# Attention operands stacked by three accumulating 32-row products from the bfloat16 parts, without row copies

## Chip, cores and metric

The kernel runs on one core of a Trainium2 chip. The metric is the time of one execution on the device in microseconds (us).

## What is computed

Eight samples of 512 tokens with 128 features go through four transformer layers with adaptive layer norms. The layers' attentions and feed-forward parts differ; the change is in the attentions of the third layer (a2) and the fourth (a3). Both are softmax attentions over q, k and v, a2 with 16 heads of width 8 and a causal mask, a3 with 8 heads of width 16 and values 128 wide. Cut to these:

```python
def _L2_attn_ref(x, w_qkv, b_qkv, w_out, b_out):
    qkv = x @ w_qkv + b_qkv
    q, k, v = jnp.split(qkv, 3, axis=-1)           # 16 heads of width 8
    attn = jnp.einsum('bhqd,bhkd->bhqk', q, k) * scale
    attn = jax.nn.softmax(jnp.where(causal[None, None], attn, -jnp.inf), axis=-1)
    out = jnp.einsum('bhqk,bhkd->bhqd', attn, v)
    return out.transpose(0, 2, 1, 3).reshape(B, T, C) @ w_out + b_out

def _L3_attn_ref(x, Wq, bq, Wk, bk, Wv, bv, gamma, beta):
    q = (xn @ Wq + bq).reshape(B, S, H, dk).transpose(0, 2, 1, 3)   # 8 heads of width 16
    k = (xn @ Wk + bk).reshape(B, S, H, dk).transpose(0, 2, 1, 3)
    v = (xn @ Wv + bv).reshape(B, S, H, D).transpose(0, 2, 1, 3)
    p = jax.nn.softmax(jnp.einsum('bhsd,bhtd->bhst', q, k) / jnp.sqrt(dk), axis=-1)
    att = jnp.einsum('bhst,bhtd->bhsd', p, v)
    return att.reshape(S, B, D, H).sum(axis=-1).reshape(B, S, D)
```

## The kernel before

**Two threads.** The layers are two threads of work: x, ln1, a0, ln2, f0, ln3, a1, ln4, f1 (layers 0 and 1) and ln5, a2, ln6, f2, ln7, ln8, a3, ln9, f3 (layers 2 and 3). First the first thread runs alone for sample 0; then seven loop passes run the second thread for sample i beside the first for sample i+1 ("the other thread" below, seen from a2 and a3); at the end the second thread runs alone for the last sample. Passes of a2 begin at 260.2, 685.3 and so on, some 423 us apart; the last part begins at about 3226 us.

**Order.** Each engine has one program, merged when the kernel is built. Every piece of a stage yields a place on a common axis, `when(stage, phase)`; `STAGES` gives each stage a length and a number of phases, both threads are scaled to the longer one (`WHOLE`), and `interleave` takes from the two threads what comes first. `STEP` and `LOOP` set the places of the steps of an attention's loop.

**The attention's prologue.** q and k leave TensorE's banks with a bias into `sq2` and `rstd2` (VectorE: L1432, L1434 in a2; L1670, L1672 in a3). Each is split into three bfloat16 parts (`att_parts_dve`): casts L1183, L1184 and subtractions L1187, L1188, with the third part only cast. Each part is 128 rows (features) by 512 tokens. For every group g of 32 rows, the three parts' rows are copied one below the other into a 96-row operand `part_rows[which][g]` (which: 0 for q, 1 for k): by ScalarE for two parts of q (`att_rows_act`, L1176, 8 copies per attention), by VectorE for the third of q and all of k (L1191 and L1192, 4 and 12 copies per attention).

**The stacks.** From these, TensorE makes 16 stacks per attention (`att_pe`): one product with a constant 0/1 table `stack_rows` of 96 rows repeats the parts of a head in eight terms, so that one product of two stacks sums all pairs of parts that matter. In a2 a stack is two products of 64 columns in the two column halves of one bank (L1218, 32 products); in a3 one of 128 columns (L1222, 16 products). They go into banks 3 to 6 in turn, q, k, q, k; ScalarE casts q out of banks 3 and 5 (L1299), VectorE k out of banks 4 and 6 (L1350), and each bank is released by its own cast (`att_stA`, `att_stD`):

```python
elif e >= 4:
    evicted = ("att_stA", "att_stD")[which]
    pe.wait_ge(sem(evicted), at(it, evicted, 8 * a + s - 1))
```

**Behind it.** The S products (L1281, in banks 3 and 4), their maxima on VectorE (L1360 in a2, L1363 in a3), the second S product with the maximum taken off (L1235, L1239), exp on ScalarE (L1310) and the product with v (L1256), in 32 or 64 overlapped steps.

**The other thread there.** Beside a2's prologue: ln1's end on VectorE (L398, L400, which writes `hp`), a0's products on TensorE (L437 to L443) and its feature maps on VectorE (L477 to L488). Beside a3's: a1, with scans on VectorE (L868), L884 to L901, L906 to L910, and products L713, L740 and L741 on TensorE.

**Start.** Constants are loaded, among them `stack_const` (512 KB), and cast on VectorE (L2176).

## Time and profile before

| | before |
|---|---|
| median of three runs | 3553.68 us (3551.16 to 3556.25) |
| profiled execution | 3553.5 us |
| its span | 3551.7 us |
| TensorE busy (products) | 2610.0 us, 73% |
| VectorE busy | 2020.7 us, 57% |
| ScalarE busy | 1245.4 us, 35% |
| GpSimd busy | 147.0 us, 4% |
| granted TensorE clock, mean | 0.761 |

In the profile PE is TensorE's products, PEld its loads of weights, DVE VectorE, ACT ScalarE, POOL GpSimd. A row in order of time begins with the start in us from the span's start and the duration of the whole row; "x4" is four instructions in one row; what stands in brackets is the idle time ahead and who ended it. L with a number is a line of the kernel. The granted clock is a share of full speed, 2.4 GHz.

### The profile page before, as it was taken

Reading aid. Unit: us, or ns where it says so; the run is one execution under the profiler, and the core shown is the slowest. Engines: PE = TensorE matmul, PEld = TensorE weight load, DVE = VectorE, ACT = ScalarE, POOL = GpSimd, SP = SyncE. Lnnn points to the kernel's source line nnn. Section 1 sums busy time; section 2 is a strip of 40 time slices with the busy share of each in tenths; the row PEclk is TensorE's granted clock in tenths of the full one; section 3 lists DMA queues with packets and bytes.
Section 4 is the critical chain, followed back from the end, with each engine's and each line's share of the span. In section 5 each row is a group of like instructions: output and inputs, shape, how many; then the busy total and the mean of one; then the engine's idle time right before and its main releaser. Section 6 shows DMA issues by size and latency. Waiting matters only on the chain.

```text
span 3551.7 us, 46628 instructions
## 1 busy us (share of the span) xinstructions
PE 2610.0 (73%) x14292; PEld 1291.9 (36%) x14346; DVE 2020.7 (57%) x5081; ACT 1245.4 (35%) x2472; POOL 147.0 (4%) x516
## 2 busy tenths in 40 slices
PE   3667877678676886778776787768877688676776
PEld 2442433324333343424334243332433334342223
DVE  3346475564756557564665647565475655756463
ACT  0223333433333424333332434343333332433332
POOL 0001000010000100001000100001000020000100
PEclk7667778778786887777876778876778778777786
DMA  4000000000000000000000000000000000000000
GB/s 157 0 4 1 13 1 1 7 1 13 1 1 7 1 12 1 1 7 13 1 1 7 1 13 0 1 7 1 12 1 1 4 1 12 1 1 4 12 1 3
DMA packets 19454, 29.22 MB, mean 8 GB/s; under 512 B 3366, under 2 KB 13555, under 8 KB 18676
## 3 DMA queue, kind: packets, MB, share of 16 engines
q1 hardware_dynamic: 19188, 25.96, 2.1%
q8 instruction: 132, 2.16, 0.3%
q14 instruction: 134, 1.10, 0.1%
HBM read 23.86 MB, written 2.10 MB: 7 GB/s over the span
## 4 chain that ended last, share of the span: by engine, by line
PE 51%; DVE 27%; issue 11%; ACT 8%; another core or an unknown queue 1%; SPq 1%; DVEq 1%; DMA 0%; ACTq 0%
PE bank L1256 7%; PE bank L1281 4%; PE bank L1235 2%; PE bank L372 2%; PE bank L1239 2%; PE bank L566 2%; DVE bank L1360 2%; DVE sq L398 2%; DVE small L1363 1%; PE bank L582 1%; PE bank L1064 1%; PE bank L1471 1%; PE bank L542 1%; PE bank L376 1%
## 5 line engine op out<-in xcount | busy, mean ns | idle before, releaser
L1310 ACT ACTIVATE wide<-bank 128x512 f32<-128x512 f32 (+3 forms) x768 | 335.0, 489 | 583.4 <-PE bank L1239 581.9
L1256 PE MATMUL bank<-wide 128*64 128x512 f32 (+3 forms) x1536 | 380.1, 584 | 13.2 <-issue 13.2
L1360 DVE CUSTOM_DVE_ANT_0 bank<-bank,const 128x128 f32<-128x128 f32 (+3 forms) x512 | 248.6, 507 | 225.2 <-PE bank L1281 210.9
L1281 PE MATMUL bank<-tiles 128*128 128x512 bf16 (+4 forms) x730 | 247.3, 403 | 164.6 <-DVE small L1360 78.8
L1333 POOL TENSOR_SCALAR_AFFINE_SELECT wide<-wide 128x128 f32<-128x128 f32 x512 | 146.8, 295 | 3174.3 <-ACT wide L1310 3168.7
L1363 DVE TENSOR_REDUCE small<-bank 128x1 f32<-128x512 f32 x256 | 165.7, 685 | 122.4 <-PE bank L1281 67.3
L1235 PE MATMUL bank<-tiles 128*128 128x512 bf16 (+4 forms) x760 | 196.5, 372 | 30.2 <-ACT wide L1310 25.8
L1281 PEld LDWEIGHTS bank<-tiles 64*128 64x128 bf16 (+1 forms) x768 | 63.8, 100 | 390.1 <-DVE small L1360 169.4
L1222 PE MATMUL bank<-wide,stack_rows 96*128 96x512 bf16 x128 | 57.1, 613 | 132.3 <-ACT wide L1176 86.3
L398 DVE TENSOR_TENSOR sq<-bank,rstd 128x256 f32<-128x256 f32 x144 | 60.5, 420 | 151.7 <-ACT rstd L391 150.6
L1319 ACT ACTIVATE max_rows<-bank 128x512 bf16<-128x512 f32 x96 | 57.6, 600 | 248.5 <-PE bank L1266 248.5
L1239 PE MATMUL bank<-max_rows,minus_max 32*128 32x512 bf16 (+3 forms) x768 | 140.4, 362 | 0.0
L1256 PEld LDWEIGHTS bank<-wide 128*64 128x64 f32 x1536 | 87.2, 149 | 95.9 <-issue 73.8
L1299 ACT ACTIVATE tiles<-bank 128x512 bf16<-128x512 f32 x128 | 74.9, 597 | 118.5 <-PE bank L1222 66.9
L1594 DVE SCALAR_TENSOR_TENSOR wide<-wide,bank 128x512 f32<-128x512 f32 x64 | 43.9, 686 | 120.5 <-ACT wide L1546 118.7
L1235 PEld LDWEIGHTS bank<-tiles 64*128 64x128 bf16 (+1 forms) x768 | 58.7, 99 | 132.2 <-ACT wide L1310 79.3
L1350 DVE CAST tiles<-bank 128x512 bf16<-128x512 f32 x128 | 82.7, 686 | 39.1 <-PE bank L1218 24.8
L1176 ACT ACTIVATE wide<-tiles 32x512 bf16<-32x512 bf16 x128 | 80.4, 628 | 60.2 <-DVE tiles L1184 58.7
L376 PE MATMUL bank<-sq,const 128*128 128x256 f32 x288 | 89.9, 440 | 11.3 <-ACT sq L383 10.3
L1546 ACT ACTIVATE wide<-bank 128x512 f32<-128x512 f32 x64 | 37.4, 596 | 170.9 <-PE bank L1476 170.8
L383 ACT ACTIVATE sq<-bank 128x256 f32<-128x256 f32 x144 | 51.0, 383 | 129.9 <-PE bank L372 122.8
L372 PE MATMUL bank<-X,const 128*128 128x256 f32 x224 | 76.2, 471 | 19.9 <-DVE X L1442 13.1
(476 smaller groups left out, 5020.6 us busy)
## 6 DMA issues: line engine op xcount, KB each, us to landing
wide<-in_L_ffn_attention_mask SPq DMA_DIRECT2D x8, 1024.0 KB, 5.2
f<-in_L_ffn_f SPq DMA_DIRECT2D x1, 2048.0 KB
f<-in_f_down SPq DMA_DIRECT2D x1, 2048.0 KB
x_tok<-in_L_attn_x SPq DMA_DIRECT2D x8, 256.0 KB, 3.5
out<-tiles SPq DMA_DIRECT2D x8, 256.0 KB, 2.8
tiles<-in_f_raw SPq DMA_DIRECT2D x1, 1728.0 KB
wide<-in_wmod SPq DMA_DIRECT2D x1, 1536.0 KB
const<-in_const SPq DMA_DIRECT2D x1, 933.5 KB
```

The lines of the kernel that those rows point to most:

```text
L372: nc.tensor.matmul(b[v], k("center"), src[:, half_of(v)], start=True, stop=True).then_inc(sem(f"ln_mean{th}"), 1)
L376: nc.tensor.matmul(b[2 + v], mean_m, s[:, half_of(v)], start=True, stop=True).then_inc(sem(f"ln_var{th}"), 1)
L398: nc.vector.tensor_tensor(s[:, half_of(v)], b[v], r[:, half_of(v)], ALU.mult).then_inc(sem(own), 1)
L1235: nc.tensor.matmul(ps[T_BANK[half]][:, o:T], k_stack[s][r, 128 * j:128 * j + 128], q_stack[s][r, o:T], start=True, stop=False, tile_positi ...
L1239: nc.tensor.matmul(ps[T_BANK[half]][:, o:T], minus_max[r, :], max_rows[r, p % 2, o:T], start=False, stop=True, tile_position=(r.start, 0), ...
L1256: nc.tensor.matmul(ps[7][64 * half:64 * half + 64, o:T], values[:, c:c + 64], exps[:, (2 * v + half) % 8, o:T], start=v % (steps // 2) == ...
L1281: nc.tensor.matmul(ps[S_BANK[half]][:, 0:L], q_stack[s][r, 128 * i:128 * i + 128], k_stack[s][r, 0:L], start=True, stop=True, tile_positio ...
L1310: nc.scalar.activation(exps[:, e % 8, o:T], ps[T_BANK[half]][:, o:T], ACT.Exp).then_inc(sem("att_exp"), 1)
L1333: nc.gpsimd.affine_select(exps[:, e % 8, o:o + 128], exps[:, e % 8, o:o + 128], [[1, 128]], ALU.is_ge, 0.0, base=0, channel_multiplier=-1) ...
L1350: nc.vector.tensor_copy(k_stack[s], ps[3 + (2 * s + 1) % 4][:]).then_inc(sem("att_stD"), 1)
L1360: nc.vector.tensor_tensor_reduce(ps[S_BANK[half]][:, 0:L], ps[S_BANK[half]][:, 0:L], k("causal")[:, T - L:T], 1.0, -3.0e38, ALU.add, ALU.m ...
L1363: nc.vector.tensor_reduce(top, ps[S_BANK[half]][:], AX.X, ALU.max).then_inc(sem("att_max"), 1)
```

## The change

The parts' rows are no longer copied. A stack is now three products, one for each part, that accumulate in a bank. Each reads 32 rows of a part where they are, at one of four row groups of the array (0, 32, 64, 96), with its own 32 rows of a wider constant table. In a2 a step b makes two stacks of q (banks 3 and 4), then two of k (banks 5 and 6), four products to a round and three rounds to a pair of stacks: 96 products. In a3 a step makes two of q and two of k at once, one row group and one bank each: 48 products. A step waits until both casts of the step before have left a pair's banks (in a2 ScalarE's for q, VectorE's for k; in a3 both for all). `LOOP` goes from 16 to 14, a2 and a3 are two steps shorter in `STAGES`, and the parts are placed closer together; the table `stack_const` is three times as large (1536 KB), and `to_gather` and the raw table lie in other tiles.

```diff
-          [("ln5", 6, 5), ("a2", 106, 106), ("ln6", 6, 5), ("f2", 52, 52), ("ln7", 6, 5), ("ln8", 6, 5), ("a3", 92, 92), ("ln9", 6, 5), ("f3", 62, 62)])
+          [("ln5", 6, 5), ("a2", 104, 104), ("ln6", 6, 5), ("f2", 52, 52), ("ln7", 6, 5), ("ln8", 6, 5), ("a3", 90, 90), ("ln9", 6, 5), ("f3", 62, 62)])
...
-        stack_rows = sb("stack_rows", [128, 2, T], BF16)
+        stack_rows = sb("stack_rows", [128, 3, 2, T], BF16)
...
-        LAG, LOOP = 7, 16
+        LAG, LOOP = 7, 14
...
-        def att_rows_act(act, it, a, stage):
-            for j in range(2):
-                yield when(stage, 4.5 + 2.5 * j)
-                act.wait_ge(sem("att_parts"), at(it, "att_parts", 3 * a + j + 1))
-                for g in range(4):
-                    i = nc.scalar.activation(part_rows[0][g][32 * j:32 * j + 32], q_part[j][32 * g:32 * g + 32], ACT.Copy)
-            i.then_inc(sem("att_rowsA"), 1)
...
             for j in range(3):
-                yield when(stage, 3.5 + 2.5 * j)
+                yield when(stage, 3.5 + 1.75 * j)
                 nc.vector.tensor_copy(q_part[j], qf)
                 nc.vector.tensor_copy(k_part[j], kf).then_inc(sem("att_parts"), 1)
...
-                for g in range(4):
-                    if j == 2:
-                        nc.vector.tensor_copy(part_rows[0][g][32 * j:32 * j + 32], q_part[j][32 * g:32 * g + 32])
-                    i = nc.vector.tensor_copy(part_rows[1][g][32 * j:32 * j + 32], k_part[j][32 * g:32 * g + 32])
...
+        def stacks_of(width, which, b):
+            if width == 8:
+                return (b, 4 + b)
+            c, x = b // 2, (b + which) % 2
+            return (2 * x + c, 4 + 2 * x + c)
...
+            def stacked(which, b, j):
+                for e, s in enumerate(stacks_of(width, which, b)):
+                    o = ps[3 + 2 * which + e]
+                    if causal:
+                        for half in range(2):
+                            g = s // 4 + 2 * half
+                            r, c = slice(32 * g, 32 * g + 32), 256 * which + 64 * (s % 4)
+                            i = nc.tensor.matmul(o[64 * half:64 * half + 64, :], stack_rows[r, j, 0, c:c + 64], parts[which][j][r],
+                                                 start=(j == 0), stop=(j == 2), skip_group_check=True, tile_position=(r.start, 64 * half))
+                    else:
+                        r, c = slice(32 * (s // 2), 32 * (s // 2) + 32), 256 * which + 128 * (s % 2)
+                        i = nc.tensor.matmul(o[:], stack_rows[r, j, 1, c:c + 128], parts[which][j][r],
+                                             start=(j == 0), stop=(j == 2), skip_group_check=True, tile_position=(r.start, 0))
+                    if j == 2:
+                        i.then_inc(sem("att_stack"), 1)
+
+            for b in range(4):
+                yield when(stage, 9.5 + 1.1 * b)
+                if b == 0:
+                    pe.wait_ge(sem("att_parts"), at(it, "att_parts", 3 * a + 3))
                 if causal:
+                    for which in range(2):
+                        if b >= 1:
+                            evicted = ("att_stA", "att_stD")[which]
+                            pe.wait_ge(sem(evicted), at(it, evicted, 8 * a + 2 * b))
+                        for j in range(3):
+                            stacked(which, b, j)
                 else:
+                    if b >= 1:
+                        pe.wait_ge(sem("att_stA"), at(it, "att_stA", 8 * a + 2 * b))
+                        pe.wait_ge(sem("att_stD"), at(it, "att_stD", 8 * a + 2 * b))
+                    for j in range(3):
+                        for which in range(2):
+                            stacked(which, b, j)
...
-                act.wait_ge(sem("att_stack"), at(it, "att_stack", 16 * a + 2 * s + 1))
-                nc.scalar.activation(q_stack[s], ps[3 + 2 * s % 4][:], ACT.Copy).then_inc(sem("att_stA"), 1)
+            for b in range(4):
+                yield when(stage, 10 + 1.1 * b)
+                for e, s in enumerate(stacks_of(width, 0, b)):
+                    act.wait_ge(sem("att_stack"), at(it, "att_stack", 16 * a + 4 * b + e + 1))
+                    nc.scalar.activation(q_stack[s], ps[3 + e][:], ACT.Copy).then_inc(sem("att_stA"), 1)
...
+                for e, s in enumerate(stacks_of(width, 1, b)):
+                    dve.wait_ge(sem("att_stack"), at(it, "att_stack", 16 * a + 4 * b + e + 3))
+                    nc.vector.tensor_copy(k_stack[s], ps[5 + e][:]).then_inc(sem("att_stD"), 1)
```

Since the merge goes by places, instructions move. Line numbers of the changed kernel differ: stacks L1207 (a2) and L1211 (a3), casts L1309 and L1360, S products L1291, a2's maxima L1370, a0's feature maps from L479, a1's products L742 and L743.

The first place is TensorE in a3, the last stacks and what follows. Before:

```order
L1214 REGISTER_ALU
L1222 MATMUL bank3<-wide2,stack_rows 128x512 [waits att_stA]
L1222 MATMUL bank4<-wide2,stack_rows 128x512 [waits att_stD]
L1214 REGISTER_ALU
L1222 MATMUL bank5<-wide2,stack_rows 128x512 [waits att_stA]
L1222 MATMUL bank6<-wide2,stack_rows 128x512 [waits att_stD]
L1272 REGISTER_ALU
L1281 MATMUL bank4<-tiles2 128x512 [waits att_stD,att_stA]
L1281 MATMUL bank3<-tiles2 128x512
L735 REGISTER_ALU
L740 MATMUL bank0<-tiles 128x64 [waits a1_vector]
```

The same place on TensorE in the changed kernel, from the end of the last step's third round:

```order
L1211 MATMUL bank5<-tiles2,stack_rows 128x512
L1211 MATMUL bank6<-tiles2,stack_rows 128x512
L1282 REGISTER_ALU
L1291 MATMUL bank4<-tiles2 128x512 [waits att_stD,att_stA]
L1291 MATMUL bank3<-tiles2 128x512
L1287 REGISTER_ALU
L1291 MATMUL bank4<-tiles2 128x512 [waits att_max]
L1287 REGISTER_ALU
L1291 MATMUL bank3<-tiles2 128x512 [waits att_max]
L737 REGISTER_ALU
L742 MATMUL bank0<-tiles 128x64 [waits a1_vector]
```

The single waits for each bank are gone (a step waits once, at its head), and two S products that wait for maxima stand between the first S pair and the other thread's block of L740 (now L742).

The second place is VectorE in a2, from the last casts of the stacks to the first maxima. Before:

```order
L1350 CAST tiles2<-bank4 128x512 [waits att_stack]
L1349 REGISTER_ALU
L1350 CAST tiles2<-bank6 128x512 [waits att_stack]
L477 TENSOR_SCALAR tiles<-bank0,vecs 128x512 [waits a0_eq]
L478 REGISTER_ALU
L479 SCALAR_TENSOR_TENSOR tiles<-tiles 128x512 [waits vector1]
L480 REGISTER_ALU
L481 ISA [waits vector1]
L485 TENSOR_SCALAR tiles<-bank1 128x256 [waits a0_v,a0_ek]
L487 REGISTER_ALU
L485 TENSOR_SCALAR tiles<-bank2 128x256 [waits vector1]
```

The same place on VectorE in the changed kernel:

```order
L1360 CAST tiles2<-bank5 128x512 [waits att_stack]
L1359 REGISTER_ALU
L1360 CAST tiles2<-bank6 128x512 [waits att_stack]
L1365 ISA
L1370 ISA bank4,small2<-bank4,const 128x128 [waits att_s]
L1370 ISA small2 128x1
L1365 REGISTER_ALU
L1370 ISA bank3,small2<-bank3,const 128x128 [waits att_s]
L1370 ISA small2 128x1
L479 TENSOR_SCALAR tiles<-bank0,vecs 128x512 [waits a0_eq]
L480 REGISTER_ALU
```

The first two maxima (bank 4 and bank 3) are now ahead of the other thread's L477 (now L479), and the casts are from banks 5 and 6.

The third place is VectorE in a3, ahead of the parts. Before:

```order
L1670 TENSOR_SCALAR sq2<-bank3,vecs 128x512 [waits a3_q,ln_h2]
L1672 TENSOR_SCALAR rstd2<-bank4,vecs 128x512 [waits a3_k]
L1673 REGISTER_ALU
L865 ISA [waits vector2]
L868 SCALAR_TENSOR_TENSOR wide1<-const,wide1 128x128 [waits a1_scalar]
L868 SCALAR_TENSOR_TENSOR wide1<-const,wide1 128x128 x3
L870 REGISTER_ALU
L871 COPY shifted<-wide1 128x4x127 [waits vector1]
```

The same place on VectorE in the changed kernel:

```order
L870 SCALAR_TENSOR_TENSOR wide1<-const,wide1 128x128 [waits a1_scalar]
L870 SCALAR_TENSOR_TENSOR wide1<-const,wide1 128x128 x3
L872 REGISTER_ALU
L873 COPY shifted<-wide1 128x4x127 [waits vector1]
L874 REGISTER_ALU
L875 REGISTER_ALU [waits vector1]
L876 TENSOR_TENSOR tiles<-wide1 128x512 [waits a1_vector]
L877 REGISTER_ALU
L1678 TENSOR_SCALAR sq2<-bank3,vecs 128x512 [waits a3_q,a1_vector]
L1680 TENSOR_SCALAR rstd2<-bank4,vecs 128x512 [waits a3_k]
```

The other thread's scans (L868, now L870) are now ahead of q and k (L1670 and L1672, now L1678 and L1680).

## Rows read from the trace of the kernel before

**Rows 1.** The page, chain that ended last: shares of the span by engine.
```profile
PE 51%; DVE 27%; issue 11%; ACT 8%; another core or an unknown queue 1%; SPq 1%; DVEq 1%; DMA 0%; ACTq 0%
```

**Rows 2.** Start: a stretch of the loads (time, busy by engine, clock, DMA, GB/s), a cast.
```profile
5.00:35.00 30.00, 0.00 (x0) 0.00 (x0) 0.00 (x0) 0.00 (x0) 0.00 (x0) 1.00 1.04 384
...
41.50 0.69 DVE L2176 CAST stack_rows<-tiles 128x1024 bf16<-128x1024 f32 x1
```

**Rows 3.** Groups of instructions by line and form, whole span: busy, mean ns, idle before.
```profile
L1350 DVE CAST tiles<-bank 128x512 bf16<-128x512 f32 x128 | 82.7, 686 | 39.1 <-PE bank L1218 24.8 <-PE bank L1222 12.4
...
L1299 ACT ACTIVATE tiles<-bank 128x512 bf16<-128x512 f32 x128 | 74.9, 597 | 118.5 <-PE bank L1222 66.9 <-PE bank L1218 51.5
...
L1222 PE MATMUL bank<-wide,stack_rows 96*128 96x512 bf16 x128 | 57.1, 613 | 132.3 <-ACT wide L1176 86.3 <-DVE tiles L1350 37.4 <-DVE wide L1192 8.6
...
L1192 DVE COPY wide<-tiles 32x512 bf16<-32x512 bf16 x192 | 53.9, 281 | 1.8
...
L1191 DVE COPY wide<-tiles 32x512 bf16<-32x512 bf16 x64 | 18.3, 286 | 1.2
```

**Rows 4.** VectorE in order of time, a2 of the first pass: start, us, instruction.
```profile
264.50 1.16 DVE L1192 COPY wide<-tiles 32x512 bf16<-32x512 bf16 x4
...
267.80 1.18 DVE L1192 COPY wide<-tiles 32x512 bf16<-32x512 bf16 x4
...
270.23 0.41 DVE L400 TENSOR_SCALAR hp<-sq,mod_now 128x256 f32<-128x256 f32 x1
...
276.08 4.88 DVE L1350 CAST tiles<-bank 128x512 bf16<-128x512 f32 x8 [2.61 <-PE bank L1218]
...
281.22 0.75 DVE L477 TENSOR_SCALAR tiles<-bank,vecs 128x512 f32<-128x512 f32 x1 [0.27 <-ACT tiles L460]
...
284.80 0.30 DVE L1360 CUSTOM_DVE_ANT_0 bank<-bank,const 128x128 f32<-128x128 f32 x1 [0.29 <-DVE tiles L488]
```

**Rows 5.** TensorE in order of time, the same stretch.
```profile
270.69 2.08 PE L437 MATMUL bank<-hp,wq 128*128 128x512 f32 x2 [6.33 <-DVE hp L400]
...
275.41 4.81 PE L1218 MATMUL bank<-wide,stack_rows 96*64 96x512 bf16 x32
281.10 0.23 PE L1281 MATMUL bank<-tiles 64*128 64x128 bf16 x2 [0.88 <-DVE tiles L1350]
```

**Rows 6.** TensorE in order of time: first stack products of a2; a pair of row groups.
```profile
275.41 0.84 PE L1218 MATMUL bank<-wide,stack_rows 96*64 96x512 bf16 x6
...
548.85 0.39 PE L1239 MATMUL bank<-max_rows,minus_max 32*128 32x512 bf16 x2
```

**Rows 7.** VectorE in order of time, a3 of the first pass.
```profile
489.44 0.75 DVE L1670 TENSOR_SCALAR sq<-bank,vecs 128x512 f32<-128x512 f32 x1 [1.29 <-PE bank L1629]
...
510.31 2.09 DVE L1350 CAST tiles<-bank 128x512 bf16<-128x512 f32 x3
...
518.10 0.42 DVE L906 TENSOR_TENSOR tiles<-tiles 128x256 f32<-128x256 f32 x1 [0.84 <-ACT tiles L825]
...
522.87 1.29 DVE L1363 TENSOR_REDUCE small<-bank 128x1 f32<-128x512 f32 x2
```

**Rows 8.** TensorE in order of time, the same stretch.
```profile
503.40 2.31 PE L1222 MATMUL bank<-wide,stack_rows 96*128 96x512 bf16 x5 [12.33 <-ACT wide L1176]
511.06 1.46 PE L1222 MATMUL bank<-wide,stack_rows 96*128 96x512 bf16 x3 [5.34 <-DVE tiles L1350]
...
519.59 0.68 PE L740 MATMUL bank<-tiles 64*128 64x64 f32 x2 [1.59 <-DVE tiles L907]
...
525.81 0.61 PE L1281 MATMUL bank<-tiles 128*128 128x512 bf16 x1
```

**Rows 9.** One stretch of a3: us, busy by engine, granted clock, DMA.
```profile
503.00:511.00 8.00, 2.31 (x5) 0.54 (x5) 7.39 (x18) 2.14 (x4) 0.00 (x0) 0.50 0.00 0
```

**Rows 10.** TensorE in order of time: stacks of a2 and a3 in the last part.
```profile
3238.52 6.33 PE L1218 MATMUL bank<-wide,stack_rows 96*64 96x512 bf16 x32 [8.62 <-DVE wide L1192]
...
3415.88 6.36 PE L1222 MATMUL bank<-wide,stack_rows 96*128 96x512 bf16 x16 [8.56 <-DVE wide L1192]
```

More of the change, by code:

```diff
@@ L72, in constant_table @@
     return np.concatenate([np.asarray(v, dtype=np.float32) for v in parts.values()], axis=1), at
+PRODUCTS = ((0, 0, 1, 1, 0, 2, 1, 2), (0, 1, 0, 1, 2, 0, 2, 1))
 def stack_table():
     p = np.arange(128)[:, None]
-    products = (np.array([0, 0, 1, 1, 0, 2, 1, 2]), np.array([0, 1, 0, 1, 2, 0, 2, 1]))
     cols = []
-    for width in (HD4, D16):
-        c = np.arange(8 * width)[None, :]
-        term, dim = c // width, c % width
-        for which in range(2):
-            for member in range(32 // width):
-                cols.append((p % 32 == width * member + dim) & (products[which][term] == p // 32))
+    for part in range(3):
+        for width in (HD4, D16):
+            c = np.arange(8 * width)[None, :]
+            term, dim = c // width, c % width
+            for which in range(2):
+                for member in range(32 // width):
+                    cols.append((p % 32 == width * member + dim) & (np.array(PRODUCTS[which])[term] == part))
     return np.concatenate(cols, axis=1).astype(np.float32)
@@ L1132, in build @@
         k_part = [bf_view(u[10])[:, 0, :], bf_view(u[10])[:, 1, :], bf_view(u[11])[:, 0, :]]
+        parts = (q_part, k_part)
         q_stack = [bf_view(u[p // 2])[:, p % 2, :] for p in range(8)]
@@ L1137, in build @@
         oT, sums = u[8], u[10]
-        rows_bf = wide2[:, 0:4].rearrange("p a b -> p (a b)").bitcast(BF16).rearrange("p (n t) -> p n t", t=T)
-        part_rows = [[rows_bf[0:96, 4 * which + g, :] for g in range(4)] for which in range(2)]
         nmax, nrest = [small2[:, 0:8], small2[:, 8:16]], small2[:, 16:24]
         spread_o = wide2[0:64, 0:2].rearrange("p a b -> p (a b)")
-        LAG, LOOP = 7, 16
+        LAG, LOOP = 7, 14
         S_BANK, T_BANK = (3, 4), (5, 6)
@@ new lines, in att_pe @@
+            for b in range(4):
+                yield when(stage, 9.5 + 1.1 * b)
+                if b == 0:
+                    pe.wait_ge(sem("att_parts"), at(it, "att_parts", 3 * a + 3))
+                if causal:
+                    for which in range(2):
[4 more added lines that the diff above has]
+                            stacked(which, b, j)
+                else:
+                    if b >= 1:
+                        pe.wait_ge(sem("att_stA"), at(it, "att_stA", 8 * a + 2 * b))
+                        pe.wait_ge(sem("att_stD"), at(it, "att_stD", 8 * a + 2 * b))
+                    for j in range(3):
+                        for which in range(2):
+                            stacked(which, b, j)
@@ L1425, in a2_act @@
             att_ones_act(act, it, 4, k("head8")).then_inc(sem("a2_ones"), 1)
-            yield from att_rows_act(act, it, 0, "a2")
             yield from att_act(act, it, 8, 0, "a2")
@@ L1659, in a3_act @@
             att_ones_act(act, it, 2, k("head16")).then_inc(sem("a3_ones"), 1)
-            yield from att_rows_act(act, it, 1, "a3")
             yield from att_act(act, it, 16, 1, "a3")
@@ L2073, in second_dve @@
             assert seen["vector2"] == STEPS["vector2"], seen
-        loads = [(const[:], d["const"]), (raw_stack, d["stack_const"].rearrange("p (n c) -> p n c", n=2)), (raw_earlier, d["earlier"]),
+        loads = [(const[:], d["const"]), (raw_stack, d["stack_const"].rearrange("p (j n c) -> p j n c", j=3, n=2)), (raw_earlier, d["earlier"]),
                  (raw_spreads, d["spread"])]
```

37 lines of the change are left out of this document (6 added, 31 removed).

## The prediction

> **What bounds the kernel now.** I read the chain of waits first [rows 1]: TensorE holds 51% of it, VectorE 27%, ScalarE 8%. No single engine is the bound, so a removed instruction counts only where it stands on that chain. The change touches three places, which I then read in order of time: the start, the prologue of the causal attention (a2) and that of the full one (a3). The loop runs both seven times beside the other thread, and once more they run without it: eight of each.
>
> The profiled run took 3553.5 us, 1.8 more than its span and 0.2 less than the median of three (3553.68); I count from 3553.5. A measurement of this kernel can tell about 0.2% from no change, that is 7.1 us: "same" is 3546.6 to 3560.8.
>
> **Start: +4.1 us.** Loads keep the DMA engines full at 384 GB/s [rows 2]. The stack constant grows from 512 to 1536 KB; 1.05 MB more at that rate is 2.7 us. VectorE's cast of it took 0.69 us for 1024 columns, in a run of casts without gaps that follows the loads [rows 2]; 3072 columns add twice that, 1.4 us. Both are on the path.
>
> **Copies: what goes.** VectorE loses 16 copies per attention, (53.9 + 18.3)/16 = 4.5 us [rows 3]; were all 72 us of them on the path, the kernel would take 3481. ScalarE loses its 8 copies. The largest wait of the stacks is put down to these: 86.3 us of TensorE's idle time ahead of L1222 [rows 3]. It is no gain by itself, since VectorE is late next, as a3 will show.
>
> **a2 in the loop.** Between the second and third parts VectorE makes hp for the other thread, up to 270.64 [rows 4]. Ahead of that stand two sets of four copies, 1.16 and 1.18 us [rows 4]; without them hp comes 2.3 us earlier. TensorE first takes the other thread's L437 block on hp, from 270.69, and begins the stacks at 275.41 [rows 5]; that block does not shrink, so they begin at 273.1. The other eight copies ran beside that block: worth nothing.
> Now the stacks. Before, each of four banks was released singly, products ran beside the casts out of other banks, and from the first product to the first S product (L1281) it took 281.10 - 275.41 = 5.7 us [rows 5]; VectorE's eight casts, 4.88 us without a gap [rows 4], set it. Now a pair of banks is filled by three accumulating rounds, and its next fill waits until both casts are out. One cycle of the k pair:
> - three rounds. The nearest row is three pairs of column tiles, one behind the other: 0.84 us, 0.22 for each further pair [rows 6]. Two products in row groups 0 and 64, into two banks, took 0.39 together [rows 6], about what one such pair takes. So two groups run at once, and I take four at the price of a pair: 0.84. The other bound, four one by one, is rival 4.
> - two casts: eight took 4.88 and one takes 0.69 [rows 3, 4], so 0.60 between starts and 1.29 for two.
> - two hand-overs: the last cast ended at 280.96 and S began at 281.10 [rows 4, 5], 0.14 at most for one; I take 0.1 for both.
>
> That is 2.23 us. The q pair isn't later: ScalarE's cast is 597 ns against 686 [rows 3]. With q's first rounds ahead, 273.1 + 2 x 0.84 + 0.05 + 1.29 + 3 x 2.23 = 282.8, and S at 282.9 against 281.10: +1.8. Something comes back: the first two maxima (L1360) now stand ahead of the L477 block, which ran from 281.22 and let the first maximum begin only at 284.80 [rows 4]. The next S products come early, but that block of 3.6 us still has to run; I give 0.4 for it. Per pass +1.4, over seven **+10**.
>
> **a3 in the loop.** VectorE runs one line here: q and k, after 1.29 us of waiting for TensorE at 489.44, the parts with their copies, a block of the other thread, and only then the k casts from 510.31 [rows 7]. TensorE began the stacks at 503.40 and stood for VectorE up to 511.06 [rows 8]. The new order puts the other thread's scan ahead of q and k, which fills the 1.29, and 4.4 of copies go: the first k cast moves from 510.31 to 504.6. But then come three whole cycles. The granted clock was 0.50 from 503 to 511 [rows 9], that is the lower level, 1.2 GHz. At 2.4 GHz a cycle is 2.23 and the last cast ends at 504.6 + 1.29 + 3 x 2.23 = 512.6; at 1.2 GHz the rounds take 1.7, a cycle 3.1, and it ends at 515.2. Before, it ended at 518.10 - 0.84 = 517.26 [rows 7]: a gain of 2.1 to 4.7 us.
> Most of it is given back behind. Before, TensorE did the first S pair, then the other thread's L740/L741 block from 519.59, and the second S pair at 525.81 [rows 8]. Now the second S pair stands ahead of that block. It waits for the maxima of the first, and these stand behind L906 to L910 on VectorE: 4.8 us from L906 at 518.10 to the first maximum at 522.87 [rows 7]. With L906 0.84 behind the last cast, at 513.4 to 516.0, both maxima are out 4.8 + 1.3 later, and the block starts at 519.6 to 522.2 and ends 6.2 later, at 525.8 to 528.4. The second S pair is then done, about 1 us moved ahead. Between a gain of 4.7 (nothing given back) and a loss of 2.6 (the block alone decides) I take -0.5, near the loss's side since the chain runs through VectorE and that block: over seven passes **-3.5**.
>
> **The two without the other thread: -1.2.** Nothing hides the copies there, so each loses 4.5. The stacks took 6.33 and 6.36 us [rows 10], and S came about 1 later: 7.4. By the same cycles a2 needs 9.8 at 2.4 GHz and 14 at 1.2, a3 9 and 12.3. The mean, 11.3, is 3.9 more than 7.4: a gain of 0.6 each.
>
> **Sum:** 3553.5 + 4.1 + 10 - 3.5 - 1.2 = 3562.9, so **3563 us**, 0.3% slower. Beside this the merge, by slightly shorter stages (338 steps for 342), shifts single instructions in the stretches f0, f1 and f2. No row prices that; I bound it by 2 us a pass either way, the size of the terms above.
>
> **One bank, two row groups.** a2's rounds write one bank from groups 0 and 64, into different partitions. No row has that: the pairs that share a bank in [rows 6] read the same rows. The Trainium skill (TensorEngine Tiling (Array Packing), Restrictions and Gotchas) says that different row tiles write different banks and cannot be in one bank at the same time. No row here shows it; by that rule the time would be rival 2's, without it the sum's.
>
> **The rivals.**
> 1. *Faster.* VectorE has 72 us less to do, and a3's prologue is on the chain. If the clock rises in its denser stacks, and the S pairs rather than the L740 block set what follows, 3.5 us of the 4.7 stay; and if a2's longer stacks are covered by the L477 block, which must run before later maxima anyway, they cost 0: 3553.5 + 4.1 - 7 x 3.5 - 1.2 = 3532. Against it: the wait for both casts of a pair, and the order behind S. It decides where a3's first S pair comes before about 515.
> 2. *Row groups of one bank take turns.* a2 has six turns a set instead of three, 3 x 0.22 = 0.65 more, four sets in line: 2.6 us more on each of eight: 3563 + 21 = 3584. For it: the case is in no row. Against it: the pairs of column tiles write disjoint partitions of one bank, and run at once [rows 6].
> 3. *The wait ahead of the L740 block decides.* The second S pair waits for VectorE's L906 to L910 and the maxima, and all that the other thread has on TensorE stands behind it. If the block alone sets the pass, a3 costs 2.2 instead of gaining 0.5: 3563 + 7 x 2.7 = 3582. It decides if the block starts after about 521.8 in the first pass's frame; that needs the lower clock in the stacks, which the row of 0.50 speaks for.
> 4. *No groups at once.* A set of twelve takes 12 x 0.22 + 0.2 = 2.8 instead of 0.84. a2: eight sets in a row on TensorE, 22 us instead of 9.8, +12; a3: three cycles of 2 more, +6: 8 x 18 = +144, 3707. Against it: the pair in groups 0 and 64 [rows 6].
>
> **Chances.** Forecast 0.42 (its own range 3550 to 3575), rival 1 0.28, rival 2 0.10, rival 3 0.14, rival 4 0.04, none of these 0.02. Faster by over 0.2%: 0.27 of rival 1, 0.04 of the forecast, in all 0.31. Same: 0.18 of the forecast, 0.01 of rival 1 and 0.01, in all 0.20. Slower: 0.20 of the forecast, rivals 2 to 4 and 0.01, in all 0.49. The range leaves out rival 4, the far side of rival 1 and what lies beyond rivals 2 and 3 where they meet or the order adds to them: 3526 to 3593.
>
> **What would show it.** Right: the start's work ends 4 us later; from pass start to hp in a2 is 2.3 us less; stack products start four at a time a few ns apart, twelve in about 0.84 us at 2.4 GHz; a2's S begins 9 to 10 us after its first stack product; a3's k casts begin 5.6 us earlier from k and then go in pairs with gaps of 0.9 to 1.8 us; TensorE waits for maxima ahead of the L740 block. Wrong: a set of twelve over 1.3 us at 2.4 GHz (rivals 2, 4); a2's S not later in its pass (rival 1); or a pass changed by over 3 us though these steps are as said, which would put the cause into the order of the other stretches.

## The result

The changed kernel took **3582.33 us** (median of 5 runs, 3578.17 to 3610.38) against 3553.68 (5 runs, 3550.97 to 3560.75): ratio **1.0105**, 95% interval 1.0071 to 1.014, so slower by an interval clear of 1 (the two medians alone are 28.7 us, 0.8%, apart). The profiled run is the slowest of the five, 3610.38 us with a span of 3608.5, so a second profile of the same kernel (run e1_again below, span 3578.6) stands beside it where lengths of stretches are compared.

The page of the first profile shows the busy time of each engine and its share of the chain that ended last. VectorE has 67 us less to do than before and ScalarE 84, and TensorE has 57 more; on the chain [rows 1] VectorE's share fell from 27% to 24% and TensorE's rose from 51% to 54%.

```profile
PE 2666.9 (74%) x15114; PEld 1324.6 (37%) x15114; DVE 1953.3 (54%) x4825; ACT 1161.2 (32%) x2344; POOL 149.0 (4%) x516
...
PE 54%; DVE 24%; issue 11%; ACT 9%; SPq 1%; DVEq 1%; DMA 0%; ACTq 0%
```

These are the groups by line and form that answer to [rows 3]. A product of 32 rows takes as long as one of 96 did (L1211 618 ns, before L1222 613), and there are 768 (L1207) and 384 (L1211) in place of 256 and 128; that four run at once makes up for it.

```profile
L1360 DVE CAST tiles<-bank 128x512 bf16<-128x512 f32 x128 | 82.5, 686 | 110.0 <-PE bank L1207 67.1 <-PE bank L1211 42.0
...
L1309 ACT ACTIVATE tiles<-bank 128x512 bf16<-128x512 f32 x128 | 69.5, 595 | 224.9 <-PE bank L1211 124.0 <-PE bank L1207 100.9
...
L1207 PE MATMUL bank<-tiles,stack_rows 32*64 32x512 bf16 x768 | 54.0, 393 | 17.4 <-ACT tiles L1309 6.2 <-DVE tiles L1360 5.2 <-DVE tiles L1177 5.0
...
L1211 PE MATMUL bank<-tiles,stack_rows 32*128 32x512 bf16 x384 | 46.9, 618 | 117.0 <-DVE tiles L1360 67.6 <-DVE tiles L1177 49.4
```

**Start** (to [rows 2]): VectorE's cast in the changed kernel, then the first product that waits for the end of that line of casts, after and before. The cast is 1.07 us longer and the product 3.3 later.

```profile
43.71 1.76 DVE L2184 CAST stack_rows<-tiles 128x3072 bf16<-128x3072 f32 x1
```

```profile
60.42 1.88 PE L2140 MATMUL bank<-wide 128*128 128x8 f32 x8 [12.01 <-DVE wide L2216]
```

```profile
57.15 3.16 PE L2132 MATMUL bank<-wide 128*128 128x8 f32 x14 [11.04 <-DVE wide L2208]
```

**a2, first pass** (to [rows 4, 5]): VectorE, then TensorE, in order of time, from the first profile. From the start of the pass (261.61, where VectorE takes q out of its bank) hp is ready after 7.6 us instead of 10.4. Twelve products, in four row groups and two banks at a time, take 0.84 us, the price of three pairs in [rows 6]; the granted clock is 1.00 there, as it was before. The k casts go in pairs 2.22 apart, with 0.93 of waiting between. The first S product follows the first stack product by 9.6 us where it was 5.7. The first maximum comes 0.4 behind S, ahead of the other thread's block.

```profile
268.77 0.41 DVE L402 TENSOR_SCALAR hp<-sq,mod_now 128x256 f32<-128x256 f32 x1
...
275.68 1.29 DVE L1360 CAST tiles<-bank 128x512 bf16<-128x512 f32 x2 [5.69 <-PE bank L1207]
277.89 1.29 DVE L1360 CAST tiles<-bank 128x512 bf16<-128x512 f32 x2 [0.93 <-PE bank L1207]
...
284.18 0.30 DVE L1370 CUSTOM_DVE_ANT_0 bank<-bank,const 128x128 f32<-128x128 f32 x1 [0.56 <-PE bank L1291]
```

```profile
269.24 2.03 PE L439 MATMUL bank<-hp,wq 128*128 128x512 f32 x2 [5.12 <-DVE hp L402]
...
274.15 1.49 PE L1207 MATMUL bank<-tiles,stack_rows 32*64 32x512 bf16 x24
...
278.18 0.84 PE L1207 MATMUL bank<-tiles,stack_rows 32*64 32x512 bf16 x12 [0.32 <-ACT tiles L1309]
...
281.46 0.84 PE L1207 MATMUL bank<-tiles,stack_rows 32*64 32x512 bf16 x12 [0.43 <-DVE tiles L1360]
283.77 0.23 PE L1291 MATMUL bank<-tiles 64*128 64x128 bf16 x2 [1.47 <-DVE tiles L1360]
```

**a3, first pass** (to [rows 7, 8]): two rows of TensorE before, then TensorE and VectorE in the changed kernel. The granted clock is 0.50 from 498 to 516, the lower level, 1.2 GHz; there twelve products take 1.47 us and a cycle (from one pair of k casts to the next) 2.97. From q's product (L1638 at 489.67; before, L1629 at 488.20) the first S product comes after 26.7 us instead of 29.4. Then TensorE waits 5.13 us for the maxima, ahead of the second S pair, and the other thread's block of L742 (before: L740) starts 34.0 us after q's product instead of 31.4.

```profile
488.20 1.12 PE L1629 MATMUL bank<-h,wqk 128*128 128x512 f32 x2 [0.62 <-DVE h L400]
...
517.62 0.38 PE L1281 MATMUL bank<-tiles 128*128 128x512 bf16 x1 [1.11 <-DVE tiles L1350]
```

```profile
489.67 1.13 PE L1638 MATMUL bank<-h,wqk 128*128 128x512 f32 x2 [0.62 <-DVE h L402]
...
498.94 1.47 PE L1211 MATMUL bank<-tiles,stack_rows 32*128 32x512 bf16 x12 [6.40 <-DVE tiles L1177]
507.44 1.47 PE L1211 MATMUL bank<-tiles,stack_rows 32*128 32x512 bf16 x12 [7.04 <-DVE tiles L1360]
510.42 1.47 PE L1211 MATMUL bank<-tiles,stack_rows 32*128 32x512 bf16 x12 [1.51 <-DVE tiles L1360]
...
513.39 1.47 PE L1211 MATMUL bank<-tiles,stack_rows 32*128 32x512 bf16 x12 [0.46 <-DVE tiles L1360]
516.37 1.01 PE L1291 MATMUL bank<-tiles 128*128 128x512 bf16 x2 [1.50 <-DVE tiles L1360]
522.51 1.21 PE L1291 MATMUL bank<-tiles 128*128 128x512 bf16 x2 [5.13 <-DVE small L1373]
523.64 0.69 PE L742 MATMUL bank<-tiles 64*128 64x64 f32 x2
```

```profile
506.01 1.29 DVE L1360 CAST tiles<-bank 128x512 bf16<-128x512 f32 x2
508.98 1.29 DVE L1360 CAST tiles<-bank 128x512 bf16<-128x512 f32 x2 [1.69 <-PE bank L1211]
...
516.98 0.42 DVE L908 TENSOR_TENSOR tiles<-tiles 128x256 f32<-128x256 f32 x1 [0.76 <-ACT tiles L827]
...
521.76 2.68 DVE L1373 TENSOR_REDUCE small<-bank 128x1 f32<-128x512 f32 x4
```

**A whole pass.** A pass is cut into seven stretches, one behind the other: from the start of a2 (VectorE takes q out of its bank) to its first S product; to a2's output product (this is "a2's loop"); to f2's first product; to q's product of a3; to a3's first S product ("a3's prologue"); to a3's output product ("a3's loop"); to the next pass ("the tail"). A row gives start and end, length, the busy time of PE, PEld, DVE, ACT and POOL with the number of instructions, the granted clock, the share of the DMA engines and GB/s. First the second pass before, then the third pass of the second profile of the changed kernel.

```profile
685.31:707.04 21.73, 13.53 (x58) 6.66 (x58) 16.96 (x40) 12.18 (x24) 0.00 (x0) 0.81 0.00 1
707.04:819.09 112.05, 90.46 (x566) 37.45 (x567) 62.44 (x203) 42.00 (x99) 18.44 (x64) 0.77 0.00 1
819.09:830.15 11.06, 6.88 (x28) 5.05 (x27) 3.08 (x6) 4.28 (x8) 0.00 (x0) 0.69 0.28 95
830.15:911.21 81.06, 70.53 (x202) 36.11 (x202) 45.72 (x94) 22.51 (x43) 0.00 (x0) 0.83 0.00 1
911.21:940.73 29.52, 10.76 (x33) 4.61 (x34) 25.06 (x57) 15.23 (x26) 0.00 (x0) 0.65 0.00 0
940.73:1014.82 74.09, 62.03 (x622) 27.82 (x627) 44.50 (x96) 30.36 (x59) 0.00 (x0) 0.79 0.01 1
1014.82:1108.10 93.28, 65.49 (x272) 40.31 (x274) 51.89 (x132) 28.61 (x54) 0.00 (x0) 0.72 0.03 7
```

```profile
1114.25:1136.86 22.61, 14.40 (x122) 6.88 (x121) 13.12 (x24) 8.85 (x20) 0.00 (x0) 0.85 0.00 1
1136.86:1252.63 115.77, 92.97 (x566) 40.85 (x567) 61.91 (x203) 41.15 (x95) 18.76 (x64) 0.78 0.00 1
1252.63:1266.04 13.41, 9.22 (x28) 6.39 (x28) 3.09 (x6) 4.29 (x8) 0.00 (x0) 0.50 0.22 79
1266.04:1343.71 77.67, 69.20 (x202) 35.49 (x202) 45.74 (x94) 22.63 (x43) 0.00 (x0) 0.85 0.00 0
1343.71:1370.55 26.84, 9.70 (x64) 3.89 (x66) 20.48 (x41) 9.71 (x18) 0.00 (x0) 0.68 0.00 1
1370.55:1447.41 76.86, 60.65 (x622) 27.24 (x627) 44.63 (x96) 30.32 (x59) 0.00 (x0) 0.82 0.00 1
1447.41:1540.94 93.53, 65.66 (x272) 41.02 (x274) 51.95 (x132) 27.95 (x54) 0.00 (x0) 0.71 0.02 7
```

As means over seven passes, before and in the second profile: the first four stretches together ("a2's four stretches" below, though they take in f2), 227.0 and 228.5; a3's prologue, 29.5 and 26.9; a3's loop, 74.1 and 77.8; the tail, 93.1 and 93.5. A pass is 423.8 and 426.7. In the first profile it is 430.2, and its tail 96.2, though the order is the same. The start adds 2.1 up to the first pass, the last part 4.7 (10.8 in the first profile). So of the 26.9 us by which the second profile's span is over before's, 2.1 lie in the start, 10.2 in a2's four stretches, 7.5 in a3's two, 2.4 in the tail and 4.7 in the last part.

The 7.5 us of a3 go with the granted clock. In five of the seven passes of the second profile, at 0.82 in the loop, a3's two stretches take 103.6 to 104.0 us, as before (103.4 to 103.9): the prologue's gain is lost again. In the other two, at 0.77 and 0.76, they take 106.4 and 107.7.

### The profile page after: what moved, and what is told of

Same layout as the page of the kernel before. It is cut to its first block, busy times and chain, and to the rows that moved or that the text cites. A ratio compares the mean times of both kernels' runs of the same rounds, so it can differ in the third digit from the quotient of the medians.

```text
span 3608.5 us, 47772 instructions
## 1 busy us (share of the span) xinstructions
PE 2666.9 (74%) x15114; PEld 1324.6 (37%) x15114; DVE 1953.3 (54%) x4825; ACT 1161.2 (32%) x2344; POOL 149.0 (4%) x516
## 4 chain that ended last, share of the span: by engine, by line
PE 54%; DVE 24%; issue 11%; ACT 9%; SPq 1%; DVEq 1%; DMA 0%; ACTq 0%
PE bank L1266 8%; PE bank L1291 4%; PE bank L1245 3%; PE bank L568 3%; PE bank L1249 2%; PE bank L374 2%; PE bank L378 1%; DVE sq L400 1%; ACT max_rows L1329 1%; PE bank L1066 1%; ACT rstd L390 1%; PE bank L1276 1%; PE bank L728 1%; DVE small L1373 1%; DVE tiles L1360 1%
## 5 line engine op out<-in xcount | busy, mean ns | idle before, releaser
L1266 PE MATMUL bank<-wide 128*64 128x512 f32 (+3 forms) x1536 | 388.3, 592 | 13.2 <-issue 13.2
L1291 PE MATMUL bank<-tiles 128*128 128x512 bf16 (+4 forms) x768 | 251.0, 407 | 183.7 <-DVE small L1373 61.3
L1370 DVE CUSTOM_DVE_ANT_0 bank<-bank,const 128x128 f32<-128x128 f32 (+3 forms) x512 | 248.4, 507 | 223.7 <-PE bank L1291 217.9
L1245 PE MATMUL bank<-tiles 128*128 128x512 bf16 (+4 forms) x768 | 211.7, 379 | 30.4 <-ACT wide L1320 24.9
L1291 PEld LDWEIGHTS bank<-tiles 64*128 64x128 bf16 (+1 forms) x768 | 60.3, 99 | 409.0 <-issue 132.4
L1360 DVE CAST tiles<-bank 128x512 bf16<-128x512 f32 x128 | 82.5, 686 | 110.0 <-PE bank L1207 67.1
L1309 ACT ACTIVATE tiles<-bank 128x512 bf16<-128x512 f32 x128 | 69.5, 595 | 224.9 <-PE bank L1211 124.0
L1211 PE MATMUL bank<-tiles,stack_rows 32*128 32x512 bf16 x384 | 46.9, 618 | 117.0 <-DVE tiles L1360 67.6
L568 PE MATMUL bank<-wide,f 128*128 128x64 f32 x512 | 101.7, 392 | 22.1 <-ACT wide L601 22.1
L568 PEld LDWEIGHTS bank<-wide,f 128*128 128x128 f32 x512 | 101.3, 305 | 25.2 <-ACT wide L601 23.9
L378 PE MATMUL bank<-sq,const 128*128 128x256 f32 x288 | 93.5, 460 | 16.1 <-ACT sq L385 15.4
L374 PE MATMUL bank<-X,const 128*128 128x256 f32 x224 | 87.2, 535 | 19.0 <-DVE X L1451 13.1
L1603 DVE SCALAR_TENSOR_TENSOR wide<-wide,bank 128x512 f32<-128x512 f32 x64 | 44.0, 687 | 97.8 <-ACT wide L1555 96.1
```

Source lines behind the costliest of these rows:

```text
L374: nc.tensor.matmul(b[v], k("center"), src[:, half_of(v)], start=True, stop=True).then_inc(sem(f"ln_mean{th}"), 1)
L378: nc.tensor.matmul(b[2 + v], mean_m, s[:, half_of(v)], start=True, stop=True).then_inc(sem(f"ln_var{th}"), 1)
L568: i = nc.tensor.matmul(ps[DOWN[n]][:, 64 * (q % 8):64 * (q % 8) + 64], f2[:, q, :], inner[:, q, :], start=True, stop=True)
L1245: nc.tensor.matmul(ps[T_BANK[half]][:, o:T], k_stack[s][r, 128 * j:128 * j + 128], q_stack[s][r, o:T], start=True, stop=False, tile_positi ...
L1266: nc.tensor.matmul(ps[7][64 * half:64 * half + 64, o:T], values[:, c:c + 64], exps[:, (2 * v + half) % 8, o:T], start=v % (steps // 2) == ...
L1291: nc.tensor.matmul(ps[S_BANK[half]][:, 0:L], q_stack[s][r, 128 * i:128 * i + 128], k_stack[s][r, 0:L], start=True, stop=True, tile_positio ...
```

## The experiments

Two explanations stand against each other. Theory "order": the second S pair of a3 now waits for maxima ahead of the other thread's block, and the block's delay is what the pass loses. Rival "banks": the wait for both casts of a pair makes the stacks longer, and that is the loss. Each kernel is compared with runs of the kernel before on the same chip; ratios stand to those. Lengths of stretches are means over the seven passes of one profiled execution.

**The changed kernel again.**

> The changed kernel once more, for a second profile and the spread of its times. Both theories: 3575 to 3610 us, median near 3582; in a3 the other thread's L742 block starts 7.3 us after the first S product again. If the last part's loss (335.8 us against 325.1 before) and the slower tails of passes 1 to 5 are only the granted clock of one execution, another profile shows them elsewhere or not at all, with the same order and the same waits.

Ratio 1.0086 (1.0061 to 1.011), 3585.24 us. The a3 order and waits are as in the first profile (the block 34 us after q's product), while the first profile's longer tails are gone and the last part is 329.8 instead of 335.8. This profile is 27 us over before: 20 are the passes' 2.9 us each, about 7 are start and last part. The first profile is 57 us over before, 30 more with the same instructions and order; they belong to that execution.

**One S pair moved behind the block.**

```diff
-                    yield loop_at(stage, n, 0.4)
+                    yield loop_at(stage, n, 1.4 if stage == "a3" and n == 1 else 0.4)
```

> The changed kernel with one pair of S products of a3 (the second) moved behind the other thread's L742 block on TensorE, nothing else. Theory 'order' (the pair's wait for maxima holds the block back): the block starts 1.5 to 2 us after the first S product instead of 7.3, a3's prologue and loop together lose what they lost, 2 us or more per pass, so 3545 to 3568 us. Rival 'banks' (the stacks' waits for both casts of a pair cost the time): the block comes earlier but the S steps fall behind by as much, 3575 to 3590.

Ratio 1.0028 (1.0011 to 1.0045), 3563.88 us, against 1.0086, as "order" had named: two thirds of the loss is gone by four rows of TensorE's program. a3's loop is 74.4 us again (mean of seven), and what its prologue gains stays, so a3's two stretches are 3.4 us a pass shorter than in the second profile, 24 us in all. TensorE in a3, first pass:

```profile
516.59 0.38 PE L1291 MATMUL bank<-tiles 128*128 128x512 bf16 x1 [1.74 <-DVE tiles L1360]
518.48 0.68 PE L742 MATMUL bank<-tiles 64*128 64x64 f32 x2 [1.51 <-DVE tiles L909]
```

The block follows 1.9 us after the first S product (2.0 before the change). The stacks and their waits are untouched, so "banks" alone falls for a3.

**Places as before, and the shift alone.**

```diff
...
-        LAG, LOOP = 7, 14
+        LAG, LOOP = 7, 16
```

The first of the two runs gives the changed kernel the places of before (this edit, with 106 and 92 steps in `STAGES`); the second does the reverse, in the kernel before.

> The changed kernel with the places of before (LOOP 16, a2 106 and a3 92 steps). Theory 'order': the order behind the stacks is that of before, the block starts 2 us after the first S product, and the 2.85 us that a3's prologue gains are kept: 3540 to 3565. Rival 'banks': 3575 to 3590, since the stacks are the same.

Ratio 1.0069 (1.0043 to 1.0094), 3579.71 us: outside what "order" had named and inside the range of "banks". Its profile is of the fastest of its six runs, 3570.51 us. There the block starts 1.7 us after the first S product and a3's prologue and loop are 101.6 us a pass where before has 103.7, as "order" wants for a3. But a2's first S comes 23.4 us after the pass's start (22.4 with the places of the change, 21.4 before), the tail is 94.4, and the last part 329.7. So the order decides what a3's stretches take; it doesn't account for the whole loss.

> The kernel before with the places of the change (LOOP 14, a2 104 and a3 90 steps), its stacks and copies untouched. Theory 'order': the second S pair of a3 stands ahead of the L740 block and waits for maxima behind L910, so the block starts about 7 us after the first S product instead of 2: 3570 to 3600. Rival 'banks': the shift does little, 3545 to 3562.

Ratio 1.0106 (1.007 to 1.0142), 3592.34 us. The kernel before, given the change's places alone and none of its stacks, is as slow as the change. a3's loop is 78.4 us a pass for 74.1. But the shift moves other instructions too: a3's two stretches hold 22 of the 45 us by which its profile is over before's, and a2's loop is 118.8 us a pass for 114.9.

**The pair moved ahead, in the kernel before.**

```diff
-                yield loop_at(stage, n, 0)
+                yield loop_at(stage, n, -0.2 if stage == "a3" and n == 1 else 0)
...
-                    yield loop_at(stage, n, 0.4)
+                    yield loop_at(stage, n, -0.2 if stage == "a3" and n == 1 else 0.4)
```

> The kernel before, with one pair of S products of a3 (the second) moved ahead of the other thread's L740 block on TensorE, nothing else; the reverse of the earlier move in the changed kernel. Theory 'order': the block starts 7 to 8 us after the first S product instead of 1.9, and a3's loop takes 3 to 5 us more per pass: 3572 to 3592 us. If the wait is hidden by other work of the pass, 3548 to 3560.

Ratio **1.011** (1.0083 to 1.0137), 3588.76 us: the same four rows, moved the other way, cost the kernel before what the whole change costs. a3's loop is 77.5 us a pass. TensorE in the first pass waits 5.64 us for the maxima, and the block starts 36.6 us after q's product instead of 31.4. Not all of the time lies there: a3's two stretches, 3.2 us a pass longer, hold 22 of the 48 us by which the profile is over before's. The rest is in a2's loop (118.1 for 114.9) and the tail (95.8 for 93.1), where no instruction was moved; whether the wait in a3 brings that about is not shown.

```profile
489.19 1.12 PE L1629 MATMUL bank<-h,wqk 128*128 128x512 f32 x2 [0.62 <-DVE h L400]
...
518.44 0.59 PE L1281 MATMUL bank<-tiles 128*128 128x512 bf16 x2 [0.88 <-DVE tiles L1350]
524.67 1.21 PE L1281 MATMUL bank<-tiles 128*128 128x512 bf16 x2 [5.64 <-DVE small L1363]
525.81 0.69 PE L740 MATMUL bank<-tiles 64*128 64x64 f32 x2
```

**The wait or the place?** TensorE's order as in the change, VectorE's first two maxima of a3 moved ahead of L908 to L912:

```diff
-                yield loop_at(stage, n, 0.7)
+                yield loop_at(stage, n, -0.2 if stage == "a3" and n == 0 else 0.7)
```

> The changed kernel with TensorE's order untouched (the second S pair of a3 ahead of the L742 block), but VectorE's first two maxima of a3 moved ahead of L908 to L912. Theory 'order': it is the wait for maxima, not the place of the pair, that holds the block back; the block starts 3 to 4 us after the first S product instead of 7.3: 3555 to 3570 us. Rival (the place itself costs, TensorE does the pair's work ahead of the block): 3575 to 3590.

Ratio 1.0024 (1.0002 to 1.0047), 3561.22 us. The pair is still ahead of the block, its wait is 0.57 us, and the block starts 3.1 us after the first S product. a3's two stretches are 101.4 us a pass, as with the pair behind the block. So it is the wait for VectorE, not the pair's own work.

```profile
516.86 0.59 PE L1291 MATMUL bank<-tiles 128*128 128x512 bf16 x2 [1.52 <-DVE tiles L1360]
518.02 0.39 PE L1291 MATMUL bank<-tiles 128*128 128x512 bf16 x1 [0.57 <-DVE small L1373]
518.62 0.61 PE L1291 MATMUL bank<-tiles 128*128 128x512 bf16 x1 [0.21 <-DVE small L1373]
519.95 0.68 PE L742 MATMUL bank<-tiles 64*128 64x64 f32 x2 [0.72 <-DVE tiles L909]
```

**One attention at a time**, at the places of before: the other attention keeps row copies, 96-row products and single waits (the table for them costs three more casts at the start).

```diff
...
+            if stage == OLD:
+                yield from att_parts_old(dve, it, a, qf, kf, stage)
+                return
...
```

> Places of before; a2's stacks as before (row copies, 96-row products), a3's as in the change. Theory: a2's longer stack phase costs 2 us a pass and a3's stacks gain 2 where the order behind them is that of before; so 7 x 2 less than the 3580 with both new stacks, 3552 to 3568. Rival 'both new stacks cost': 3570 or more.

> Places of before; a3's stacks as before, a2's as in the change. Theory: a2's new stacks alone cost 2 us a pass, the start 2 to 3: 3566 to 3580 us, and a2's prologue 2 us longer with the maxima behind the L477 block. Rival 'a2 is hidden by the other thread': 3550 to 3560.

With a2 as before 1.0054 (1.004 to 1.0069), 3562.99 us; with a3 as before 1.0152 (1.0135 to 1.0169), 3598.26 us, which is above everything that had been named for it. So a2's new stacks are the dearer half. But the halves don't add: 0.5 and 1.5% against 0.7 with both. In the profiles a2's first S is 2.9 us later in the second kernel, a2's loop 2.7 longer, the last part 10 longer; what makes the two last so long stays open. And the first kernel, with neither a2's new stacks nor the wait ahead of the block, is still 0.5% slower than before: a3's two stretches are 1.5 us a pass shorter in its profile, but the tail is 2.8 longer (95.9 for 93.1), in instructions that no edit touched. So a difference of half a per cent can stand in this kernel that neither theory explains.

**k first in a2**, on top of the pair moved behind:

```diff
...
-                    for which in range(2):
+                    for which in (1, 0):
...
```

> The changed kernel with the S pair of a3 behind the block, and in a2 k's rounds ahead of q's in every step. Theory: VectorE's k casts end the stacks; started 0.85 us earlier, with ScalarE's q casts then ending about together, S of a2 begins 0.4 to 0.8 us earlier: 3555 to 3565 against 3564. Rival: hidden, 3562 to 3568.

Ratio 1.0068 (1.0055 to 1.0082), 3568.86 us, above both ranges. S of a2 does come earlier (22.0 us after the pass's start for 22.4), but the time didn't follow; it is higher than the 1.0028 without this edit (measured on another chip), and in the profile the tail, which the edit doesn't touch, is 95.5 for 94.7. A local gain of 0.4 us a pass is under what this kernel lets one see.

**The start alone**, in the kernel before: its own table loaded and cast three times.

```diff
...
-            nc.vector.tensor_copy(stack_rows[:], raw_stack)
+            nc.vector.tensor_copy(stack_wide[:], raw_stack)
...
```

> The kernel before with the change's load of 1536 KB and cast of 3072 columns at the start (its own table three times, the first used) and the gather's tile where the change has it; nothing else. Theory: the start is 3.3 us longer to the first product L2140's place, and 1.5 to 3.3 us of it are left: 3548 to 3558 beside before's 3546 to 3554.

Ratio 0.9993 (0.9975 to 1.0011). The product behind the casts is 3.3 us later (60.45 for 57.15), but the first pass starts only 0.5 later (260.7 for 260.2). That point moves by more with no change to the start at all: it comes at 257.6 in the kernel before with the pair moved ahead, and at 256.1 in the next run. No loss that can be measured.

**More copies**, in the kernel before: eight more behind the parts of a3, 2 us.

```diff
...
+            if stage == "a3":
+                for g in range(4):
+                    nc.vector.tensor_copy(more[32 * g:32 * g + 32, 0, :], q_part[2][32 * g:32 * g + 32])
+                    i = nc.vector.tensor_copy(more[32 * g:32 * g + 32, 1, :], k_part[2][32 * g:32 * g + 32])
```

> The kernel before with eight more row copies on VectorE behind the parts of each a3 (into a tile that nobody reads), 2 us each time. If VectorE's line there is worth its own length, 7 to 8 of them on the path: +14 to +17, 3560 to 3570 us; if other work covers it, 3546 to 3556; if a delay there upsets the granted clock of the stretches behind it as well, as the longer tails of several kernels suggest, more than its length: 3572 or over.

Ratio 1.0048 (1.0024 to 1.0072), 3566.11 us: 17 us (9 to 26) for eight times 2, which is what had been named for "worth its own length". The profile doesn't bear that out. The copies make a3's prologue 1.3 us a pass longer, and its loop is 1.3 shorter: 103.7 us for both, as before. What is longer is the tail (95.6 for 93.1), where nothing was added. So that the copies which the change takes away in a3 were on the path is not shown by this run; the gain of 2.6 us in a3's prologue shows itself in the changed kernel's own profiles.

**The favoured parts together**: a2 and its places as before, a3 as in the change, the maxima first.

> The parts that the other runs favour: a2's stacks and places as before, a3's stacks and places as in the change with VectorE's first two maxima ahead of L908 to L912. By the sums of the stretches (a2 with what follows as before, a3's prologue and loop 2.3 us shorter per pass, start and table's casts about 2 to 3 us): 3535 to 3550 us, up to 0.4% under the kernel before. Rival (what a3 gains, the clock or the stretch behind takes back): 3550 to 3568.

Ratio 1.0044 (1.002 to 1.0068): not faster, so the rival (its 3583.3 us are above both ranges, but the kernel before took 3564.32 beside it). a3's two stretches are 101.7 us a pass, 2.0 less than before where 2.3 had been summed; but the merge scaled with 340 steps, f2's stretch is 82.8 us (80.2) and the tail 97.8 (93.1). No version beats the kernel before.

**What is shown and what is not.** Three edits of a3's order alone (the pair behind the block, the pair ahead of it in the kernel before, the maxima first) move a3's two stretches by 3.2 to 3.4 us a pass, each in the direction that the wait for maxima calls for. That the wait costs that much is shown. That a2's pairs of banks make S follow its first stack product later (9.6 us for 5.7) is shown in the trace; what this costs the whole kernel rests on the two halves above, which don't add. The differences in a2's loop, the tail and the last part, up to some 0.5% of the time, stay open.

## Why the prediction was right, and where not

Slower was right, and the time lay in the range. It lay there because the range took in rivals 2 and 3: the forecast's own range, 3550 to 3575, was missed, and its point, 3563, had a third of the loss: +9 for the +29 that was measured. By its steps, from the second profile (span 27 us over before):

- **Start**, +4.1: the load and cast came out at 3.3 together (the cast 1.07 longer where 1.4 was taken), but 2.1 was left at the first pass, and by itself it can't be measured. "Both are on the path" is not borne out: with the start alone, 0.5 was left at the first pass and nothing in the time.
- **a2**, +1.4 a pass: measured +1.5 for its four stretches, in part by luck. The mechanism was right: the cycle of the k pair was worked out at 2.23 us and is 2.22; S 9.8 us after the first stack product, measured 9.6. But S in the pass came 1.0 later rather than 1.8, since hp gained another 0.5: in the first pass VectorE no longer waits 0.75 us for k's product, whose two matmuls took 1.74 us there before and take 1.02 now. And a2's loop, which was to give 0.4 back, is 0.5 longer. The stretches between a2 and a3 moved by +2.9 and -3.0, which cancel.
- **a3's prologue**, a gain of 2.1 to 4.7: 2.6, on the side of the lower clock, with twelve products at 1.47 us where I doubled 0.84 to 1.7.
- **Behind it**, a gain of 0.5 for prologue and loop of a3 together: this step failed. What I took for near the loss's side should have been the loss: a3's two stretches are 104.7 us instead of 103.7, +1.1 a pass or 7.5 us where I had -3.5. These 11 us are the largest part of what the point missed. The block started 2.6 later after q's product, which meets rival 3's condition (after 521.8 in the first pass's frame: 522.2). Rival 3's price was 2.2 a pass, which isn't worked out in the text; measured are 1.1 in the second profile and 2.2 in the first. So that rival 3's total of 3582 meets the median is luck: of the loss, 10.2 us lie in a2's stretches and 4.7 in the last part. The mechanism and the place were in the text with a chance of 0.14; the two moves of one S pair (0.6% regained, 1.1% lost) show that it decides a3's stretches. I had set its gain, the pair done early, against its cost; but the pair's products take 1 us and the block waited five.
- **The last part**, -1.2: +4.7, so this term failed too. a2's prologue there is 1.5 shorter where 0.6 was taken, but a3's is 1.0 longer (21.6 for 20.6), at a granted clock of 0.59 where it was 0.67. The rest is behind them, in a2's loop most of all: with the same instructions it is 2.8 longer at a lower clock (before, then the second profile). Why the clock is lower there stays open:

```profile
3245.74:3325.55 79.81, 62.57 (x352) 20.08 (x353) 46.16 (x175) 32.14 (x77) 18.25 (x64) 0.83 0.00 1
```

```profile
3266.40:3349.04 82.64, 66.70 (x352) 20.64 (x353) 46.29 (x175) 32.15 (x77) 18.28 (x64) 0.75 0.00 1
```

- **Rivals 2 and 4** fall: twelve products in 0.84 us, with two row groups in one bank. Rival 1's gain in a3 is there in the two kernels without the wait (101.4 us a pass for 103.7), but a2's four stretches (+1.9 and +0.2) and the tail (+1.6 and +1.1) take back over half of it or all, and neither kernel is faster.

The bound of 2 us a pass for the order of the other stretches held in the mean of the second profile; in the first the tail alone is 3.1 longer.

## What to carry to other kernels

When a step is made shorter in a merged order, look at what now stands in front of the next long block on each in-order engine and price the whole wait, not the work that was moved ahead: here a pair of 1 us stood five for its maxima, and without that wait a3 was 3.4 us a pass shorter. Separate the edit from the shift of places that came with it: here the shift alone, in the old kernel, cost as much as the change. Look at the stretches before a time is read as the price of an edit: copies added to a3 cost 17 us, and in the profile a3 was no longer than before. And an operand that saves copies but needs a pair of banks at once gives up the overlap of products and casts: 9.6 us against 5.7 in a2.

## What the runs showed of the hardware

Two row groups wrote into different partitions of one bank at the same time: twelve products of 512 columns, in groups 0, 32, 64 and 96 and only two banks, took 0.84 us, as three pairs do in [rows 6]. The four of a round start 3 to 4 ns apart and the rounds 0.216 us apart (a2's stacks of the first pass, from 274.15), about the 0.22 of a further pair in [rows 6], so the two groups of a bank don't take turns. The Trainium skill (TensorEngine Tiling (Array Packing), Restrictions and Gotchas) says that different row tiles cannot be in one bank at the same time; for outputs in different partitions of it the trace shows otherwise.

The granted clock differs between passes and executions of one kernel with the same order: a2's loop in the kernel before took 112.1 us at 0.77 and 120.4 at 0.72, in two passes of one profile, and the tail of the changed kernel 92.2 to 98.4 us, at 0.67 to 0.74, in the seven passes of the first profile. Such stretches move by more than most terms of the sum; what decides them was not settled.
